# A graph attention layer: softmax weights in row layout, the mean of x with x as the moving operand, two pieces of the stream in flight

**Profile.** The page is one execution under the profiler, slowest core; times in us unless marked ns, Lnnn a source line. Parts: engine busy times, 40 slices in busy tenths (PEclk is TensorE's granted clock), DMA queues, the critical chain, the costliest instruction groups (busy, mean ns, idle before and its releaser), DMA issues.

```text
span 216.1 us, 2499 instructions; the slowest of 8 cores (205.4 to 216.1 us)
## 1 busy us (share of the span) xinstructions
PE 153.5 (71%) x664; PEld 115.0 (53%) x664; DVE 76.8 (36%) x459; ACT 60.2 (28%) x191; POOL 106.2 (49%) x201
## 2 busy tenths in 40 slices
PE   1536377650995976979439993949999999999300
PEld 1301024110754856648338841647899999998200
DVE  1280311503489871572053016043722221320120
ACT  8000104130033260353711160144253512223220
POOL 7820020640175078658717118109789964964061
PEclk9999999955588895599955558555555555555555
DMA  6999999999979999599981589999200000010001
GB/s 134 294 328 337 343 341 349 334 319 359 326 275 280 302 350 405 145 340 242 293 352 20 218 255 296 298 332 388 72 3 28 21 27 0 24 39 28 27 6 45
DMA packets 9141, 46.30 MB, mean 214 GB/s; under 512 B 1708, under 2 KB 3245, under 8 KB 4128
## 3 DMA queue, kind: packets, MB, share of 16 engines
q1 hardware_dynamic: 6592, 42.47, 58.7%
q0 software_dynamic: 1376, 2.55, 5.0%
q10 hardware_dynamic: 1152, 1.05, 1.4%
HBM read 45.88 MB, written 1.34 MB: 219 GB/s over the span
## 4 chain that ended last, share of the span: by engine, by line
issue 33%; PE 24%; POOL 18%; DMA 13%; DVE 7%; ACT 1%; POOLq 0%; SPq 0%; ACTq 0%; DVEq 0%
PE mean_ps L628 10%; DMA GATH<-x,ids 9%; POOL GATH L1554 7%; PE h_ps L591 5%; POOL weights L1566 4%; DMA X<-x 4%; DVE prod L811 3%; PE agg_ps L576 3%; PE edges L555 2%; PE lists L545 1%; PE peaks L565 1%; DVE places L830 1%; PE h_ps L653 1%; POOL listable L1538 1%; POOL out L1623 1%
## 5 line engine op out<-in xcount | busy, mean ns | idle before, releaser
L520 PE MATMUL pk<-ADJ,D 128*128 128x512 fp8e4 x128 | 49.1, 524 | 16.2 <-DMA ADJ<-adj 16.2
L520 PEld LDWEIGHTS pk<-ADJ,D 128*128 128x128 bf16 x128 | 14.5, 130 | 39.1 <-DMA ADJ<-adj 17.7
L1554 POOL DMA_INDIRECT GATH<-x,ids x26 | 27.6, 1062 | 8.5 <-issue 8.2
L576 PE MATMUL agg_ps<-weights,GATH 128*128 128x128 f32 (+1 forms) x96 | 21.7, 406 | 9.0 <-POOL weights L1566 9.0
L628 PEld LDWEIGHTS mean_ps<-nth,halves 128*128 128x128 f32 x124 | 27.8, 333 | 0.5
L628 PE MATMUL mean_ps<-nth,halves 128*128 128x1 f32 x124 | 26.9, 346 | 0.0
L576 PEld LDWEIGHTS agg_ps<-weights,GATH 128*128 128x128 f32 x96 | 19.9, 309 | 11.4 <-POOL weights L1566 11.0
L811 DVE CUSTOM_DVE_ANT_0 prod<-GATH,wa,picked 128x256 f32<-128x256 f32 x24 | 10.9, 500 | 33.5 <-DMA GATH<-x,ids 33.4
L555 PE MATMUL edges<-ident,zr 128*128 128x128 f32 x48 | 11.7, 401 | 14.2 <-DVE zr L880 11.1
L1566 POOL TENSOR_SCALAR weights<-rows,picked,p 128x128 f32<-128x128 f32 (+1 forms) x24 | 18.7, 785 | 4.7 <-ACT p L1341 4.6
L1576 POOL TENSOR_TENSOR halves<-X 128x1024 f32<-128x1024 f32 (+1 forms) x8 | 18.3, 2294 | 5.5 <-PE mean_ps L628 4.8
(11 more groups left out here) (201 smaller groups left out, 242.6 us busy)
## 6 DMA issues: line engine op xcount, KB each, us to landing
ADJ<-adj SPq DMA_DIRECT2D x32, 1024.0 KB, 11.1
X<-x SPq DMA_DIRECT2D x7, 1024.0 KB, 17.7
out<-Y ACTq DMA_DIRECT2D x8, 128.0 KB, 1.7
X<-x SPq DMA_DIRECT2D x1, 768.0 KB, 25.6
GATH<-x,ids POOLq DMA_INDIRECT x26, 5.2
prod<-W_T SPq DMA_DIRECT2D x1, 256.0 KB, 3.1
W_sb<-W SPq DMA_DIRECT2D x1, 256.0 KB, 18.5
X<-x SPq DMA_DIRECT2D x1, 256.0 KB, 25.6
```

The source lines that it names most:

```text
L520: done = nc.tensor.matmul(pk[t % 2][:], D16[:, k, :], low_bytes[:, 4 * b * BW:4 * (b + 1) * BW:4], start=(k == 0), stop=(k == BLOCKS - 1))
L576: nc.tensor.matmul(agg_ps[:, c * n:(c + 1) * n], gath(i, k)[:, c * P:(c + 1) * P], weights_of(i, k), start=(k == 0), stop=(k == EB[i] - 1))
L1554: pool.indirect_dma_start(out=gath(i, k), out_offset=None, in_=x, in_offset=bass.IndirectOffsetOnAxis(ap=ids[:, r, k:k + 1], axis=0), boun ...
```

**Timings so far.**

| | before |
|---|---|
| median of 3 runs | 219.78 us |
| the profiled execution's own time | 217.88 us |
| span of its slowest core (of 8: 205.4 to 216.1) | 216.1 us |
| PE / PE weight load busy | 153.5 / 115.0 us |
| DVE busy | 76.8 us |
| ACT busy | 60.2 us |
| POOL busy | 106.2 us |
| DMA, mean over the span | 214 GB/s, 46.30 MB |
| chain that ended last: issue / PE / POOL / DMA / DVE | 33 / 24 / 18 / 13 / 7% |
| packing matmuls (L520) | 49.1 us, 524 ns each |
| gathers (L1554), POOL's part | 27.6 us, 26 of them |
| landing of a 1 MB piece of adj, median after issue | 11.1 us |

**Reference program.**

```python
def _L0_gnn_ref(adjacency, features, W, attn):
    h = features @ W                       # x 8192x256, W 256x256
    s1 = h @ attn[:256, 0]
    s2 = h @ attn[256:, 0]
    e = leaky_relu(s1[:, None] + s2[None, :], negative_slope=0.2)
    e = where(adjacency > 0, e, -9e15)     # adjacency 8192x8192 int32, sparse
    h_prime = softmax(e, axis=1) @ h
    return elu(h_prime)
x = _layernorm(x + _L0_gnn_ref(adj, x, W, attn), axis=-1)
```

**Patch.** The softmax weights of a tile: before, each edge's peak is brought to the edge by one-column matmuls (`spread_peaks`), ScalarE exponentiates per edge, GpSimd builds each 128x128 block of weights (`weigh`) and TensorE sums them for the denominator. After, ScalarE exponentiates the whole masked row layout in one instruction and sums it for the denominator; TensorE transposes the blocks (`turn_probs`) and VectorE copies them out of PSUM (`copy_weights`). The mean: before, x is the stationary operand and a column of 1/N moves; after, a 128x128 tile of 1/N is stationary and x moves, 256 columns at a time. The adding of halves goes from GpSimd to VectorE. Tiles 6 and 7 add the mean to their rows without edges themselves, by one more 128x128 block in the aggregation, so that the LONELY item covers tiles 0 to 5 alone and comes before the last tile. SyncE waits until all but one of the earlier pieces have landed before it issues the next. All step tables are new.

```diff
-HEAVY, LONELY = 3, 9
+HEAVY, LONELY = 3, 8
...
             for q in range(Q):
+                if q >= IN_FLIGHT:
+                    landed = q - IN_FLIGHT
+                    sp.wait_ge(adj_loaded[landed % ADJ_RING], 16 * (landed // ADJ_RING + 1))
                 if q >= ADJ_RING:
                     sp.wait_ge(packed, q - ADJ_RING + 1)
                 sp.dma_start(ADJ[:, q % ADJ_RING, :], adj[q]).then_inc(adj_loaded[q % ADJ_RING], 16)
...
             for c in range(1, CHUNKS):
+                if c <= IN_FLIGHT:
+                    landed = Q + c - 1 - IN_FLIGHT
+                    sp.wait_ge(adj_loaded[landed % ADJ_RING], 16 * (landed // ADJ_RING + 1))
+                else:
+                    sp.wait_ge(x_loaded[c - IN_FLIGHT], 16)
...
-            def spread_peaks(i):
-                pe.wait_ge(maxed, i + 1)
-                if i >= 1:
-                    pe.wait_ge(exp_ready, i)
+            def turn_probs(i):
+                n = rows_of(i)
+                e = turn(i)
+                pe.wait_ge(exp_ready, e + 1)
+                if e >= 1:
+                    pe.wait_ge(weights_ready, e)
                 for k in range(EB[i]):
-                    done = nc.tensor.matmul(peaks[:, k:k + 1], inside[:, i % RING, k * P:(k + 1) * P],
-                                            peak[:, SLOT[i]:SLOT[i] + 1], start=True, stop=True)
-                done.then_inc(peaks_ready, 1)
+                    done = nc.tensor.transpose(turned_ps[:, k * n:(k + 1) * n], probs[0:n, e % 2, k * P:(k + 1) * P],
+                                               ident[0:n, 0:n])
+                done.then_inc(turned, 1)
...
             def aggregate(i):
...
+                    if in_tile(i):
+                        done = nc.tensor.matmul(agg_ps[:, c * n:(c + 1) * n], mean_x[:, c * P:(c + 1) * P],
+                                                lone_diag[:, TILE_OF[i] - LISTED, :], start=False, stop=True)
-                for k in range(EB[i]):
-                    done = nc.tensor.matmul(agg_ps[0:n, C * P:C * P + 1], weights_of(i, k), ones[:, 0:1],
-                                            start=(k == 0), stop=(k == EB[i] - 1))
...
-            def add_to_mean(rows, first, last):
-
-                for j in range(rows.shape[1]):
-                    for o in range(C):
-                        done = nc.tensor.matmul(mean_ps[:, o:o + 1], rows[:, j, o * P:(o + 1) * P], nth[:],
-                                                start=(first and j == 0 and o == 0), stop=last, skip_group_check=True)
-                return done
-
             def add_chunk(c):
...
-                add_to_mean(halves[:, c % 2, 0:pairs(c), :], c == 0, False).then_inc(chunk_added, 1)
+                for j in range(pairs(c)):
+                    done = nc.tensor.matmul(mean_ps[:, 0:D], nth[:], halves[:, c % 2, j, :], start=(c == 0 and j == 0),
+                                            stop=False)
+                done.then_inc(chunk_added, 1)
+
+            def finish_mean():
+                pe.wait_ge(x_end_loaded, 16)
+                for j in range(NX - LATE, NX):
+                    done = nc.tensor.matmul(mean_ps[:, 0:D], nth[:], X[:, j, :], start=False, stop=(j == NX - 1))
+                done.then_inc(mean_ready, 1)
...
-            pe.wait_ge(x_end_loaded, 16)
-            add_to_mean(X[:, NX - LATE:, :], False, True).then_inc(mean_ready, 1)
-            project_mean()
...
+            def copy_weights(i):
+                w, e = EB[i] * rows_of(i), turn(i)
+                dve.wait_ge(turned, e + 1)
+                if e >= 2:
+                    dve.wait_ge(agg_ready, e - 1)
+                dve.tensor_copy(weights[:, e % 2, 0:w], turned_ps[:, 0:w]).then_inc(weights_ready, 1)
...
+            def add_halves(c):
+                dve.wait_ge(x_loaded[c], 16)
+                if c >= 2:
+                    dve.wait_ge(chunk_added, c - 1)
+                n = pairs(c)
+                dve.tensor_tensor(halves[:, c % 2, 0:n, :], X[:, U * c:U * c + n, :], X[:, U * c + n:U * c + 2 * n, :],
+                                  ALU.add).then_inc(halved, 1)
...
-                act.wait_ge(peaks_ready, i + 1)
-                if i >= 2:
-                    act.wait_ge(weights_ready, i - 1)
-                for k in range(EB[i]):
-                    done = act.activation(p[:, i % 2, k:k + 1], peaks[:, k:k + 1], ACT.Exp, bias=zr[:, i % RING, k:k + 1],
-                                          scale=-1.0)
-                done.then_inc(exp_ready, 1)
+                n, m, w, e = rows_of(i), SLOT[i], EB[i] * P, turn(i)
+                act.wait_ge(maxed, e + 1)
+                if e >= 2:
+                    act.wait_ge(turned, e - 1)
+                act.activation(probs[0:n, e % 2, 0:w], masked[0:n, e % 2, 0:w], ACT.Exp, scale=-1.0,
+                               bias=npeak[0:n, m:m + 1], accum_out=den[0:n, m:m + 1]).then_inc(exp_ready, 1)
```

More of the change, by code:

```diff
@@ L30 @@
 EDGE_AS_FP8 = 2.0 ** -9
-HEAVY, LONELY = 3, 9
-TILE_OF = (0, 1, 2, None, 3, 4, 5, 6, 7, None)
-ITEM_OF = (0, 1, 2, 4, 5, 6, 7, 8)
-SLOT = (0, 1, 2, 9, 3, 4, 5, 6, 7, 8)
+HEAVY, LONELY = 3, 8
+TILE_OF = (0, 1, 2, None, 3, 4, 5, 6, None, 7)
+ITEM_OF = (0, 1, 2, 4, 5, 6, 7, 9)
+SLOT = (0, 1, 2, 9, 3, 4, 5, 6, 8, 7)
 EB = (4, 3, 3, 4, 2, 2, 2, 2, 2, 2)
 EB_MAX = max(EB)
-ITEMS = len(EB)
+LONE_TILES = 6
 NEAR = 8
@@ L80 @@
[L80 to L97, removed]
+POOL_CONSTS = 25
+DVE_CONSTS = 24
+STEPS = 622
+SCAN_AT = (94, 147, 217, None, 261, 305, 360, 399, None, 466,)
@@ new lines @@
+TAKE_AT = (119, 173, 238, 283, 308, 354, 397, 422, 456, 506,)
+MEASURE_AT = (120, 175, 262, 284, 335, 375, 402, 437, 485, 508,)
+SELECT_AT = (135, 194, 275, 299, 345, 388, 412, 447, 497, 519,)
+SCORE_AT = (185, 252, 320, 352, 383, 426, 457, 486, None, 558,)
+MAX_AT = (258, 273, 332, 372, 398, 435, 482, 496, None, 574,)
+WEIGH_AT = (279, 317, 350, 391, 421, 455, 513, 553, None, 584,)
+INVERT_AT = (281, 283, 348, 394, 416, 505, 507, 509, None, 580,)
+REST_AT = (340, 380, 396, 436, 484, 522, 544, 578, None, 609,)
@@ new lines @@
+OFFSETS_AT = (117, 171, 237, 281, 306, 353, 393, 421, 452, 504,)
+LIST_AT = (130, 190, 270, 294, 342, 382, 409, 444, 494, 514,)
+SPREAD_AT = (197, 262, 328, 364, 394, 432, 463, 492, None, 563,)
+TURN_AT = (274, 307, 345, 385, 419, 450, 505, 545, None, 580,)
+AGG_AT = (282, 331, 357, 396, 427, 466, 516, 556, None, 587,)
+PROJECT_AT = (298, 354, 372, 411, 435, 477, 528, 566, None, 596,)
+COPY_WORDS_AT = (90, 143, 198, None, 242, 295, 344, 394, None, 449,)
+EXP_AT = (269, 276, 341, 381, 413, 447, 494, 498, None, 577,)
@@ new lines @@
+COPY_AGG_AT = (293, 347, 364, 408, 432, 472, 521, 563, None, 594,)
+ELU_AT = (303, 358, 385, 418, 443, 514, 533, 570, None, 601,)
+SQUARE_AT = (349, 388, 399, 452, 491, 525, 547, 581, None, 612,)
+NORM_AT = (367, 410, 415, 469, 501, 541, 556, 591, None, 621,)
+NOTE_AT = (106, 164, 229, None, 273, 329, 372, 413, None, 478,)
+GATHER_AT = (140, 198, 280, 306, 349, 392, 420, 451, 501, 523,)
+SUM_REST_AT = (336, 366, 389, 433, 448, 518, 540, 574, None, 605,)
+STD_AT = (362, 405, 409, 464, 495, 536, 551, 585, None, 616,)
@@ new lines @@
+HALF_AT = (60, 450, 461, 478, 491, 501, 514, 525,)
+MEAN_AT = (316, 456, 470, 483, 496, 507, 521, 532,)
+PACK_AT = (48, 60, 73, 85, 101, 113, 126, 138, 150, 163, 175, 193, 201, 212, 225, 238, 250, 265, 277, 291, 302, 312,
+    324, 337, 349, 368, 376, 389, 402, 415, 423, 438,)
+FINISH_AT = 540
+TURN_MEAN_AT = 547
+PROJECT_MEAN_AT = 552
+RANK_AT = 173
+STRIPS_AT = 180
+COVER_AT = 309
+FAILS_AT = 543
+LEFT_AT = 562
+COPY_MEAN_AT = 544
+COPY_MEANT_AT = 550
+LONE_ELU_AT = 559
+LONE_NORM_AT = 586
+COPY_STRIPS_AT = 191
@@ L100, in gat_resnorm @@
+BAR_HEAVY_AT = 313
+STORE_HEAVY_AT = 472
+LONE_STD_AT = 577
+STORE_LONELY_AT = 591
+SUM_HEAVY_AT = 171
+MARK_HEAVY_AT = 175
+EXTRACT_AT = 198
+ORDER_AT = 228
+LONELY_AT = 374
+ADD_LONELY_AT = 563
+NOTE_FAILS_AT = 529
+NOTE_LEFT_AT = 546
+TAKE_LEFT_AT = 576
 def gat_resnorm(nc, x, adj, W, W_T, attn, out):
@@ L118, in gat_resnorm @@
     EW = EB_MAX * P
-    NEAR_W = NEAR + 3
-    FAR_W = FAR + 3
+    NEAR_W = NEAR + 2
+    FAR_W = FAR + 2
     TO_ID = float(BW * ZERO_BITS)
@@ L124, in gat_resnorm @@
     LATE = 2
+    LISTED = LONE_TILES
+    IN_FLIGHT = 2
     LON_EB = EB[LONELY]
@@ L162, in gat_resnorm @@
         far_y = sb("far_y", [HR, D])
-        lone_y = sb("lone_y", [P, LON_EB, D])
+        lone_y = halves[:, 0, 0:LON_EB, :]
         lone_h = sb("lone_h", [P, D])
@@ L172, in gat_resnorm @@
         ones = sb("ones", [P, P])
-        nth = sb("nth", [P, 1])
+        nth = sb("nth", [P, P])
+        lone_E = halves[:, 1, 0, :]
+        lone_relu = halves[:, 1, 1, :]
+        mean_x = sb("mean_x", [P, D])
+        lone_diag = sb("lone_diag", [P, T - LISTED, P])
         edge = sb("edge", [P, EW])
         edge_place = sb("edge_place", [P, EB_MAX, FAR])
-        rows1 = sb("rows1", [P, P])
         strip_start = sb("strip_start", [P, 1])
@@ L208, in gat_resnorm @@
```

(157 more changed lines are left out.)

160 lines of the change are left out of this document (55 added, 105 removed).

**Outcome.** The edit saved 14.5% of the run time.

The changed kernel took 186.81 us (median of 4 runs, 186.11 to 187.81) against 219.67 us for the kernel before, a ratio of 0.8547 (95% interval 0.8455 to 0.8639): 33 us faster, where 17 us were forecast and 194 us was the lower end of the range. Ratios are to the kernel before timed beside it, and can lie up to 1% off the quotient of the two medians. The profiled execution took 187.03 us, its slowest core 185.3 us (before 216.1).

The account below looks back on a forecast made before the run. The prediction took TensorE at half clock to bound the kernel behind the stream, with late gathers and GpSimd in the chain before. 8 (mean, clock) + 6 (end) + 3 (GpSimd, gathers) = 17 us off 219.8, or 203 us, range 194 to 214.

Parts of the forecast that it names:

- TensorE sets the end behind the stream: Behind the stream: TensorE, busy without a gap from 175 to 190 us at clock 0.50, sets the end.
- 8 us for the mean, and a few more for aggregation and projection: TensorE's tail: 256 moving columns raise the clock, taking some 8 us off the mean, a few more off aggregation and projection.
- 6 us at the end for the lonely rows: Kernel's end: the lonely rows' 14.4 us tail leaves the path, the last tile's about 8 us replaces it, 6 us saved.
- The forecast of 8 us in place of 14.4: Last tile's tail: projection ended at 195.32, store issued at 201.08, landed 1.7 us later; about 8 us against 14.4.
- 3 us for what GpSimd loses and for earlier gathers: Chain through gathers and GpSimd: removed weights and halves plus gathers landing some us sooner, together counted as 3 us.
- since TensorE's fixed order takes part of it back: Reason for counting only 3 us from GpSimd and gathers: TensorE's fixed order takes back part of that gain.
- the two terms: GpSimd's removed work: 18.7 us of weights and 18.3 us of halves, both inside the 3 us counted.
- let the denominator matmuls go without a price: Softmax weights on TensorE: the denominator matmuls go, with no us given for them.
- held the transposes equal to the peak matmuls: Softmax weights on TensorE: transposes replace the peak matmuls at about equal cost.
- two pieces in flight bring the gathers in sooner by some us: Ahead of the stream's end: gathers behind two pieces instead of five land some us sooner, within the 3 us.
- a stream that ends 10 us later as the way to a slower kernel: Slower case: stream gaps cost 10 us, mean at 1.2 GHz 5 us more, 6 us saved: 229 us; slower given 0.07.

**Why the prediction was right in direction and half in size.**

The main cause of the 33 us is work taken from TensorE and GpSimd, in three parts: the softmax weights in row layout, the mean with x moving, and the additions of one half of each piece of x to the other, which precede that sum, on VectorE instead of GpSimd. With these three parts put back, and SyncE's waits (which keep at most two pieces in flight) out, the new order alone took 222.1 us (218.0 for the kernel before beside it); with the three parts in, and the waits still out, 176.7 us. That is 45 us for the three parts under the new order. The new order and the new place of the lonely rows alone lost 4 us, and the waits cost 10 us. Put back one at a time into the changed kernel, the old weights cost 21.1 us, the halves on GpSimd 16.5 us and x stationary 11.8 us. They sum to 49 us, so the parts overlap a little. These prices belong to the new order: in the old one, x moving gained 8.4 us and the halves on VectorE about 6 us more, and whether the new order helps once the three parts are in was not timed.

- **That TensorE sets the end behind the stream, at a clock that one-column matmuls keep at half: right.** From 175 to 190 us the kernel before showed TensorE 15.0 of 15 us busy at 0.50, the 1.2 GHz level. With x moving alone the same stretch showed 0.90; with x stationary again in the changed kernel, 0.50 at 100% busy from 150 to 160 us. The Trainium skill, TensorE: Matmul & The Clock Gate, Part 1, says that the half-rate state is the default and that the hardware sets the rate by how busy the engine has been. In this case the busy time of the profile did not tell it: 100% busy went with 0.50 and 62% with 0.89.
- **8 us for the mean, and a few more for aggregation and projection at the higher clock: about right, but the few never entered the sum.** x moving took 8.4 us off the kernel before, with the extra hop in it, and putting x stationary back into the changed kernel cost 11.8 us. In busy time the mean fell from 26.9 to 16.8 us, and aggregation and projection together from 37.1 to 25.6 us.
- **6 us at the end for the lonely rows: not borne out.** The time from the last projection's start to the end shrank by 3 us only (14.4 to 11.4 us). The forecast of 8 us in place of 14.4 counted the 14.4 from the start of a projection and the 8 from the end of one, 1.9 us later, and it gave the last store 1.7 us, where 5.3 us passed from its issue to the end. Order and placement without the three parts took 4 us more than before (ratio 1.0173, interval 1.0091 to 1.0256). Which share of that is the placement and which the order was not separated.
- **3 us for what GpSimd loses and for earlier gathers, "since TensorE's fixed order takes part of it back": this is the step that failed, by size and by reasoning.** The fixed order does not take the gain back, it multiplies it. Each time GpSimd is late, TensorE stands still in front of work that is ready, packs of later pieces among it. With the old weights alone put back, TensorE waited 15.1 us for them (1.3 us for VectorE's copies), its last pack came 11 us later, and the kernel took 207.9 us. With only the halves on GpSimd it waited 15.0 us (4.5 us for VectorE's), and the kernel took 203.3 us, for 8.3 us of extra busy time. The prediction credited GpSimd's 37 us of removed work with a part of 3 us; in the changed kernel the two terms measured 21 and 17 us. Part of the 21 us is work of TensorE that the sum put at nothing: it let the denominator matmuls go without a price and held the transposes equal to the peak matmuls. Before, peaks and denominators kept TensorE busy for 8.2 and 8.1 us; the transposes take 4.4 us.
- **That two pieces in flight bring the gathers in sooner by some us: wrong in size, and not worth it.** Without the waits the changed kernel took 176.7 us instead of 186.8, and its stream ran at 333 GB/s instead of 304, while the gathers landed at a median of 7.7 us instead of 7.0; the kernel before, without such waits, had 5.2 us. The prediction had named a stream that ends 10 us later as the way to a slower kernel, and left it out of its sum. It came: the last piece landed at 155 us with the waits and at 144 us without. The gain elsewhere was larger. It was luck that this unpriced loss brought the time nearer to the forecast: without the waits the kernel gained 42 us.

The Trainium skill, GPSIMD Engine Reference, section 3.1, has a float32 addition of two tensors take 1.96 times as long on GpSimd as on VectorE. This case comes close: 2294 ns against 1238 ns for the same addition, 1.85 times. The time of the kernel moved by more than that, through the waits.

**What to carry to other kernels.**

Where engines run fixed orders that feed each other, price a removed operation by the waits that it ends on the in-order engine behind it, not by its own busy time alone; count also what a closed gap gives back in clock (eight records took 3.6 us behind a gap of 4.9 us and 2.0 us without one). Turn one-column matmuls so that the wide operand moves, when TensorE is full at the low clock. Part the scheduling ideas from the work that is removed and time each alone: here the limit on transfers in flight cost about 10 us inside a change that gained 33.

**What the runs showed of the hardware.**

- In the kernel before TensorE was 100% busy on the slowest core from 160 to 190 us, with weight loads and mostly one-column matmuls, and stayed at 0.50 of its clock. Matmuls of 256 columns for the mean in their place showed 0.76 and 0.90 at 74 and 81% busy in the kernel before, and 0.89 to 1.00 at 62 to 85% in the changed kernel (0.69 to 1.00 over its eight cores behind the stream).
- One-column matmuls among others do not always hold the clock down: with the old weights back in the changed kernel, the stretch from 150 to 160 us showed 1.00 with one-column matmuls for peaks and denominators in it. From 175 to 190 us, behind the mean, it showed 0.50 at 9.1 of 15 us busy. What took it down there was not tested.
- Eight records of 256 columns took 1.89 to 1.99 us in the stretches at full clock and 3.60 and 3.78 us right after gaps of 4.92 and 4.61 us.
- The mean cost less with x moving because of the clock. Eight of its records of 256 columns took 3.6 us at the low clock, so 62 would take an estimated 28 us there, against 26.9 us measured for the 124 records of one column. In the changed kernel, mostly at the full clock, they took 16.8 us in all.
- Two pieces of 1 MB in flight gave 304 GB/s, up to five gave 333 GB/s, in the same stretch of the same kernel.
